# The first range of tokens routed one step earlier in pass 2, and the first expert tiles loaded, turned and scaled inside it

## The chip, the cores and the metric

The kernel runs on one core of a Trainium2 chip. The metric is the device time of one execution in microseconds; for the kernel before it is the median of three runs, 1087.93 us (1086.52 to 1091.54).

## The reference, cut to what matters

A graph layer over 6250 nodes of 256 channels, in fp32:

```python
xn = layernorm(x)
x = x + gnn(xn, edges) + mix(xn)       # mix: linear attention, sigmoid gate, projection
x = x + ffn(layernorm(x))              # 8 experts, top 2 of each token

# ffn
probs = softmax(xt @ Wr + br)
top_p, top_idx = top_k(probs, 2);  weights = top_p / sum(top_p)
h = gelu((layernorm(xt) * ln_g[e] + ln_b[e]) @ W1[e] + b1[e])
y = h @ W2[e] + b2[e]
out = sum over the token's two experts of weight * y
```

## The kernel before, in words

Tokens lie in 49 tiles of 128. Pass 1 (to about 190 us) makes the projections, the keys and the attention context. Pass 2 runs over 14 units of four or three tiles (`UNITS`), and finishes the rows of x; the expert stage then runs over 105 slot tiles, each holding 128 rows of one expert (plus some empty ones).

**Pass 2.** Every engine runs the same loop over a step u, with its own instructions in a fixed order, and semaphores between them. In step u TensorE (lines 1386 to 1397) makes the gate products, `mixed(u)` and `proj(u - 1)`; ScalarE (663 to 683) the tanh of the gates, the squares of the new rows (`spreads`, line 629) and the scaling of whole units (`norms`, line 640); VectorE (1109 to 1134) `gated(u)` (line 951), the new rows of unit u - 1 (`new_rows`, line 960), and their spreads. Beside it VectorE works the gathered rows of the graph part in ten batches: `head_logits` (lines 841 to 847, waits for the gather), `head_mix` (855 to 865), `add_rows` (879, 880). The steps in which these stand are written out by hand in the tables `B_LOGITS`, `B_MIX`, `B_ADD` and, for ScalarE's exp of them, `B_ALPHA`. `SCALED[u]` says how many units have been scaled by the end of step u. GpSimd issues the gathers (457, 460) up to 257 us and the power functions that the spreads need (`inverse_spreads2`, line 410).

**Routing.** The tokens are routed in three ranges, tiles 0 to 10, 11 to 24 and 25 to 48. For a range VectorE picks the best expert (`first`, 999 to 1014, seven instructions and six more for range 0), the second best (`second`, 1016 to 1024, ending in a scan), TensorE counts positions (`counted`, 1371 to 1384), VectorE turns them into slot numbers (`place`, 1027 to 1055), and GpSimd scatters each row twice into the table of slots in DRAM (`scatter`, line 472), between its power functions by the list `AHEAD` (pairs of units and scatters). `tiles` (1074 to 1101) lists which expert and which slots each of the 105 tiles takes. The tables `FIRST`, `SECOND`, `COUNTED`, `PLACED`, `LISTED` hold the step of each for range 0. Its count stands in PSUM bank 2, those of ranges 1 and 2 in bank 0; bank 0 and 1 hold the gate products, 2 and 3 the mixed ones.

**The entry to the expert stage.** SP's queue issues all large transfers in program order (lines 298 to 332): the w2 loads of 1 MB (line 276), the store of each finished unit (311), and in step 13, behind the store of unit 12, it waits for the 22 scatters of range 0 (line 324), loads the rows of expert tiles 0 and 1 in four transfers each (line 294) and fetches the expert weights of tile 1 (line 285). In step 14 follow the store of unit 13, b2 (line 330), and the rows of tiles 2 and 3. A unit is scaled over the place that it was stored from, so `norms(u)` waits for the landing of its store (line 636). The rows of a tile are turned by VectorE (`turn`, line 1107) and scaled and shifted by ScalarE (`rows`, line 656). TensorE makes `hidden` (line 1406, 32 instructions), ScalarE the gelu (line 690), TensorE `second` (line 1417, 16 instructions), VectorE the result, and GpSimd adds it to the output (line 499). TensorE's order is hidden(0), hidden(1), second(0), the count of range 1, hidden(2), second(1), and so on by pairs.

ScalarE's last steps of the pass before:

```python
                if u == NU + 1:
                    act.wait_ge(l_f, 3 * 16)
                    act.wait_ge(s_list, 1)
                    rows(0, 0, expert(0))
                    rows(1, 1, expert(1))
                for v in range(SCALED[u - 1] if u else 0, SCALED[u]):
                    norms(v)
```

In the text T stands for the moment at which SP goes on behind its wait for the scatters of range 0.

Of the kernel before, what the change touches and what calls it, by code (L numbers as in the profile page):

```python
# [16 lines left out]
NE, HID = 8, 1024  # L17
# [23 lines left out]
def gps_layer(nc, x, edges, wk, wqT, wv, wgnn, attn, wproj, bproj, vecs, wg1, bg1, wg2,  # L41
# [7 lines left out]
    with ExitStack() as ctx:  # L49
# [159 lines left out]

        def pos_of(r):  # L210
            return bank[0] if r else bank[2]

        UNITS = [(t, min(t + 4, (g + 1) * GT)) for g in range(NG) for t in (g * GT, g * GT + 4)]
# [17 lines left out]
        BEFORE_GATHER = {8: 1, 9: 3}  # L231
        B_LOGITS, B_ALPHA, B_MIX = {0: 6, 2: 7, 4: 8, 5: 9}, {0: 5, 1: 6, 3: 7, 5: 8, 6: 9}, {0: 5, 1: 6, 3: 7, 5: 8, 6: 9}
        B_ADD = {2: 6, 4: 7, 8: 9, 9: NB}
# [3 lines left out]

        FIRST, SECOND, COUNTED, PLACED, LISTED = {6: 0}, {7: 0}, {7: 0}, {7: 0}, {10: 0}

# [3 lines left out]
        def gate_no(u, f):  # L243
            return 4 * (u // 2) + 2 * f + u % 2 + 1
# [7 lines left out]
        def _(sp):  # L252
# [45 lines left out]
            for u in range(NU + 1):  # L298
# [18 lines left out]
                if u == 11:  # L317
# [4 lines left out]
                    fetch_w1(0, 0)  # L322
                if u == 13:
                    sp.wait_ge(s_scat[0], 32 * RANGES[0][1])
                    load(0, 0, 0)
                    load(1, 1, 0)
                    fetch_w1(1, 1)
# [31 lines left out]
        def _(pool):  # L359
# [121 lines left out]

            AHEAD = [(7, 4), (8, 9), (9, 15), (10, 20), (11, 22)]
            done = 0
# [35 lines left out]
        def _(act):  # L519
# [143 lines left out]
            gates(0, 0)  # L663
            for u in range(NU + 2):
                if u < NU and u % 2 == 0:
                    gates(u // 2, 1)
                if u < NU - 1 and u % 2 == 1:
                    gates(u // 2 + 1, 0)
                if u in B_ALPHA:
                    alphas(B_ALPHA[u])  # L670
                if 1 <= u <= NU:
                    a, b = UNITS[u - 1]
                    for t in range(a, b):
                        spreads(t)
                if u == NU + 1:
                    act.wait_ge(l_f, 3 * 16)
                    act.wait_ge(s_list, 1)
                    rows(0, 0, expert(0))
                    rows(1, 1, expert(1))
                for v in range(SCALED[u - 1] if u else 0, SCALED[u]):  # L680
                    norms(v)
                if u in COUNTED:
                    odds(COUNTED[u])
# [26 lines left out]
            step_f(1, 1)  # L710
            odds(1)
            for t in range(2, 8):
                step_f(t, t % 2)
                if t == 6:
                    odds(2)
# [13 lines left out]
        def _(dve):  # L729
# [297 lines left out]
            def place(r):  # L1027
# [3 lines left out]
                dve.wait_ge(s_pos, r + 1)  # L1031
                nc.vector.tensor_copy(posb[:, 0:n * NE + NE], pos_of(r)[:, 0:n * NE + NE]).then_inc(s_posc, 1)
                dve.wait_ge(s_posc, r + 1)
# [75 lines left out]
            for u in range(NU + 2):  # L1109
                if u < NU:  # L1110
                    gated(u)
                if u in SECOND:
                    second(SECOND[u])
                if u == NU + 1:
                    turn(0, 0, 0)
                    turn(1, 1, 0)
                for v in range(SCALED[u - 1] if u else 0, SCALED[u]):
                    scaled2(v)
                if 1 <= u <= NU:
                    for t in range(*UNITS[u - 1]):  # L1120
                        new_rows(t)
                    scales2(u - 1)
                if u in B_MIX:
                    head_mix(B_MIX[u])
                if u in B_ADD:
                    add_rows(B_ADD[u])
                if u in B_LOGITS:
                    head_logits(B_LOGITS[u])
                if u in FIRST:
                    first(FIRST[u])  # L1130
                if u in PLACED:
                    place(PLACED[u])
                if u in LISTED:
                    tiles(LISTED[u])

            def result(t, u, h):
# [15 lines left out]
                nc.vector.tensor_scalar(yw[:, u, :], y1, wt[:, u, 1:2], None, ALU.mult).then_inc(f_yw, 1)  # L1152

            turn(2, 0, 1)
            turn(3, 1, 1)
            first(1)
            second(1)
            dve.wait_ge(l_b2, 16)
# [22 lines left out]
        def _(pe):  # L1181
# [138 lines left out]
            def gate(g, f):  # L1320
                for j in range(2):
                    u = 2 * g + j
                    n = (UNITS[u][1] - UNITS[u][0]) * P
                    rows = slice(j * GH, (j + 1) * GH)
                    if g or f:
                        pe.wait_ge(b_sg, gate_no(u, f - 1) if f else gate_no(u - 2, 1))
# [3 lines left out]
            def mixed(u):  # L1330
                a, b = UNITS[u]
                if u - 1 in COUNTED:
                    pe.wait_ge(s_posc, COUNTED[u - 1] + 1)
                g, j, n = a // GT, a % GT * P, (b - a) * P
# [36 lines left out]
            def counted(r):  # L1371
                a, b = RANGES[r]
                n = b - a
                pe.wait_ge(s_chosen, r + 1)
                at, of = pos_of(r), lambda v: v[:, 0:n * NE]
                tot, last = at[:, n * NE:n * NE + NE], of(incl).rearrange("p (e t) -> p e t", e=NE)[:, :, n - 1]
# [9 lines left out]
            for u in range(NU + 1):  # L1386
# [8 lines left out]
                if u in COUNTED:  # L1395
                    pe.wait_ge(b_og, 2 * u + 1)
                    counted(COUNTED[u])
# [107 lines left out]
```

## Time and profile before

| what | value |
|---|---|
| median of three runs | 1087.93 us (1086.52 to 1091.54) |
| the profiled execution, its own time | 1090.21 us |
| its span, first to last instruction | 1088.4 us |
| mean granted clock of TensorE | 0.977 |
| TensorE matmul busy | 1042.6 us (96%) |
| VectorE, ScalarE, GpSimd busy | 395.8, 503.9, 452.7 us (36%, 46%, 42%) |
| DMA | 191.85 MB, mean 176 GB/s |

The span is cut by the profile into busy time of each engine; matmul and weight load overlap. The expert stage fills the last two thirds of the span. The granted clock is given as a share of full speed: 1.00 is 2.4 GHz, 0.50 is 1.2 GHz. In the rows further down, the bracket at the end of a line of the timeline is the time that the engine sat idle before it and what ended that.

### The profile page before, as it was taken

To read this page: it belongs to the slowest core of one execution; us is meant where nothing else is said; L and a number is where in the kernel's file an instruction comes from. 1 tells how busy PE (TensorE), PEld (TensorE's weight loads), DVE (VectorE), ACT (ScalarE), POOL (GpSimd) and SP (SyncE) were. 2 spreads that over 40 slices of the span, in tenths; PEclk is the share of its full clock that TensorE was granted. 3 is DMA by queue.
4 is the path that set the end of the run, shared out by engine and by line. 5 is a ranking of instruction groups with operands and counts; after the bars stand their busy time and mean duration, and the time that the engine had idled before them with its cause. 6 is when DMAs were issued, how large, how long until landed. Compare 5 with 4: busy or idle time off the path is not lost.

```text
span 1088.4 us, 25575 instructions
## 1 busy us (share of the span) xinstructions
PE 1042.6 (96%) x6224; PEld 908.1 (83%) x6225; DVE 395.8 (36%) x1370; ACT 503.9 (46%) x1418; POOL 452.7 (42%) x377
## 2 busy tenths in 40 slices
PE   7999989888997999999999999999999999999996
PEld 5667868454556999999999999999999999999995
DVE  4562586567664553222222222222222222222221
ACT  2666541225676454444444444444444444444441
POOL 2644768785561776666224222221222222112222
PEclk9999999789898999999999999999999999999998
DMA  9233112344376988888777766666766666776662
GB/s 291 89 111 101 47 50 56 121 150 148 137 250 200 259 248 239 246 245 247 193 193 205 206 179 181 188 190 193 192 187 185 180 182 186 192 193 191 187 180 32
DMA packets 145415, 191.85 MB, mean 176 GB/s; under 512 B 92160, under 2 KB 125312, under 8 KB 130784
## 3 DMA queue, kind: packets, MB, share of 16 engines
q1 hardware_dynamic: 104880, 155.68, 46.3%
q0 software_dynamic: 24128, 35.42, 14.3%
q10 hardware_dynamic: 16368, 0.30, 1.2%
q8 instruction: 16, 0.26, 0.1%
q14 instruction: 23, 0.19, 0.1%
HBM read 149.25 MB, written 42.09 MB: 176 GB/s over the span
## 4 chain that ended last, share of the span: by engine, by line
PE 77%; POOL 10%; issue 4%; DVE 4%; DMA 3%; ACT 1%; SPq 1%; POOLq 0%; ACTq 0%; DVEq 0%
PE bank L1406 34%; PE bank L1417 33%; PE bank L1194 8%; POOL RING L457 4%; POOL RING L460 3%; POOL slots L472 2%; POOL KX L410 1%; PE bank L1189 1%; DMA RING<-al_table,edges_i 1%; DMA al_table<-KX 1%; DMA slots<-X,KX 1%; DVE RING L861 1%; SPq L294 0%; DMA X<-x_in 0%; DVE X L879 0%
## 5 line engine op out<-in xcount | busy, mean ns | idle before, releaser
L1417 PE MATMUL bank<-KX,HGT 128*128 x1680 | 379.9, 379 | 2.6 <-ACT HGT L690 2.6
L499 POOL DMA_INDIRECT rows_out<-RING,GM x105 | 163.4, 1556 | 481.1 <-DMA rows_out<-RING,GM 421.0
L690 ACT ACTIVATE HGT<-bank,GM 128x128 f32<-128x128 f32 x840 | 228.6, 383 | 284.9 <-PE bank L1406 284.8
L1417 PEld LDWEIGHTS bank<-KX,HGT 128*128 128x128 f32 x1680 | 311.3, 190 | 40.8 <-issue 2.8
L1141 DVE TENSOR_TENSOR RING<-bank,KX 128x256 f32<-128x256 f32 x105 | 44.6, 425 | 535.1 <-PE bank L1417 522.6
L1406 PEld LDWEIGHTS bank<-RING,GM 128*128 128x128 f32 x1696 | 199.6, 194 | 10.0 <-issue 7.4
L1406 PE MATMUL bank<-RING,GM 128*128 128x128 f32 x1696 | 200.1, 277 | 7.0 <-issue 7.0
L1406 PEld LDWEIGHTS bank<-RING,X 128*128 128x128 f32 x1664 | 193.8, 192 | 2.9 <-issue 0.4
L1406 PE MATMUL bank<-RING,X 128*128 128x128 f32 x1664 | 194.3, 275 | 0.2 <-DMA X<-w_in 0.2
L656 ACT ACTIVATE RING<-RING,GM 128x128 f32<-128x128 f32 x210 | 105.4, 604 | 104.0 <-issue 102.3
L472 POOL DMA_INDIRECT slots<-X,KX x98 | 96.8, 987 | 32.4 <-issue 23.9
L1194 PE MATMUL bank<-wa,KX 128*128 128x373 f32 x196 | 68.9, 491 | 0.0
L457 POOL DMA_INDIRECT RING<-xt_table,edges_i x49 | 55.7, 1136 | 23.0 <-issue 13.6
L460 POOL DMA_INDIRECT RING<-al_table,edges_i x49 | 56.2, 1147 | 14.9 <-issue 14.9
L1194 PE MATMUL bank<-KX 128*128 128x512 f32 (+2 forms) x116 | 52.1, 598 | 1.9 <-DVE KX L951 1.9
L1194 PEld LDWEIGHTS bank<-wa,KX 128*128 128x128 f32 x196 | 36.2, 196 | 18.1 <-issue 1.7
L1107 DVE STREAM_TRANSPOSE RING<-RING 128x256 f32<-128x256 f32 x105 | 46.0, 438 | 13.1 <-DMA RING<-slots 13.1
L1194 PEld LDWEIGHTS bank<-KX 128*128 128x128 f32 x116 | 23.8, 215 | 29.0 <-issue 19.2
L1194 PEld LDWEIGHTS bank<-wpx,KX 128*128 128x128 f32 x196 | 36.7, 190 | 13.5 <-issue 7.1
L1194 PE MATMUL bank<-wpx,KX 128*128 128x265 f32 x196 | 46.6, 389 | 0.0
L1315 PE MATMUL bank<-X,KX 128*128 128x258 f32 x196 | 44.6, 391 | 1.5 <-ACT KX L606 1.5
L1315 PEld LDWEIGHTS bank<-X,KX 128*128 128x128 f32 x196 | 38.2, 195 | 7.8 <-issue 1.7
(241 smaller groups left out, 805.2 us busy)
## 6 DMA issues: line engine op xcount, KB each, us to landing
GM<-w_in SPq DMA_DIRECT2D x53, 1024.0 KB
X<-w_in SPq DMA_DIRECT2D x52, 1024.0 KB
RING<-slots SPq DMA_DIRECT2D x420, 32.0 KB
KX<-w_in SPq DMA_DIRECT2D x8, 1024.0 KB, 5.4
xt_table<-KX SPq DMA_DIRECT2D x7, 1036.0 KB, 4.7
X<-x_in SPq DMA_DIRECT2D x6, 896.0 KB, 11.1
rows_out<-X SPq DMA_DIRECT2D x7, 512.0 KB, 3.1
rows_out<-X SPq DMA_DIRECT2D x7, 384.0 KB, 3.2
```

The lines of the kernel that those rows point to most:

```text
L457: nc.gpsimd.indirect_dma_start(out=ring[:, s, 0:ROW], out_offset=None, in_=xt_table, in_offset=bass.IndirectOffsetOnAxis(ap=edges_i[:, 2 * ...
L460: nc.gpsimd.indirect_dma_start(out=ring[:, s, ROW:TAB], out_offset=None, in_=al_table, in_offset=bass.IndirectOffsetOnAxis(ap=edges_i[:, 2 ...
L472: nc.gpsimd.indirect_dma_start(out=slots[:, :], out_offset=bass.IndirectOffsetOnAxis(ap=slot_i[:, t, k:k + 1], axis=0), in_=x4[:, t, :], i ...
L499: nc.gpsimd.indirect_dma_start(out=out, out_offset=bass.IndirectOffsetOnAxis(ap=idx[:, u:u + 1], axis=0), in_=yw[:, u, :], in_offset=None, ...
L656: last = nc.scalar.activation(dst, src, ACT.Identity, scale=flng_sb[:, ds(e + k * NE, 1)], bias=flnb_sb[:, ds(e + k * NE, 1)])
L690: last = nc.scalar.activation(hidT[:, u, c * P:(c + 1) * P], bank[4 + 2 * u + c // HC][:, ds(c % HC * P, P)], ACT.Gelu, bias=b1_sb[:, ds(e ...
L1107: nc.vector.transpose(xq[:, u, :], xr[:, u, :]).then_inc(f_x, 1)
L1141: nc.vector.tensor_tensor(y1, bank[1 + u][:, 0:C], b2_all[:, ds(e * C, C)], ALU.add).then_inc(f_y1, 1)
L1194: mm = nc.tensor.matmul(out, lhs(k), rhs(k), start=(k == 0), stop=(k == NK - 1))
L1315: mm = nc.tensor.matmul(bank[4 + f][:, 0:2 + C], kall[:, t * C + f * P:t * C + (f + 1) * P], xe[:, t, 0:2 + C], start=(t == 0), stop=(t == ...
L1406: mm = nc.tensor.matmul(bank[4 + 2 * u + c // HC][:, c % HC * P:(c % HC + 1) * P], w1_tile[u][:, k * HID + c * P:k * HID + (c + 1) * P], x ...
L1417: mm = nc.tensor.matmul(bank[1 + u][:, 0:C], hidT[:, u, c * P:(c + 1) * P], w2_all[:, ds(e * (2 * HC * C) + c * C, C)], start=(c == 0), st ...
```

## The change

Range 0 is routed one step earlier: first, second, count and place stand in steps 5, 6, 6 and 6 where they stood in 6, 7, 7 and 7, and `AHEAD` scatters along. The logits and the mix of the last gathered batch (9) go one step back (steps 6 and 7 where they were in 5 and 6), with ScalarE's exp. The count of range 0 stands in bank 0, and the gate product of the next group, not the mixed product of unit 8, waits for its copy. SP asks for the scatters and loads the rows of expert tiles 0 and 1 in step 12, behind the store of unit 11. VectorE turns these rows, and ScalarE scales them, in step 14, ahead of the last unit's new rows and squares. The last unit (13) is scaled behind the second gelu. VectorE makes first(1) and second(1) ahead of the turns of tiles 2 and 3.

```diff
--- before.py
+++ after.py
@@ -207,9 +207,6 @@
         by_tile = slots[:, :].rearrange("(t p) c -> t p c", p=P)
         by_chunk = slots[:, 0:C].rearrange("(t b i) (j c) -> t j b i c", b=32, i=4, j=4)
 
-        def pos_of(r):
-            return bank[0] if r else bank[2]
-
         UNITS = [(t, min(t + 4, (g + 1) * GT)) for g in range(NG) for t in (g * GT, g * GT + 4)]
         NU = len(UNITS)
         SUBS = [(0, 2), (2, 5)] + [(a, a + 4) for a in range(5, NT, 4)]
@@ -229,13 +226,13 @@
         A2_LOGITS, A2_ALPHA, A2_MIX = {4: 2, 9: 3, 12: 4}, {4: 2, 9: 3, 12: 4}, {2: 1, 5: 2, 10: 3}
         A2_ADD = {11: 1}
         BEFORE_GATHER = {8: 1, 9: 3}
-        B_LOGITS, B_ALPHA, B_MIX = {0: 6, 2: 7, 4: 8, 5: 9}, {0: 5, 1: 6, 3: 7, 5: 8, 6: 9}, {0: 5, 1: 6, 3: 7, 5: 8, 6: 9}
+        B_LOGITS, B_ALPHA, B_MIX = {0: 6, 2: 7, 4: 8, 6: 9}, {0: 5, 1: 6, 3: 7, 5: 8, 7: 9}, {0: 5, 1: 6, 3: 7, 5: 8, 7: 9}
         B_ADD = {2: 6, 4: 7, 8: 9, 9: NB}
 
         SCALED = [0, 0, 0, 0, 1, 3, 3, 4, 5, 7, 9, 10, 11, 12, 13, 14]
 
 
-        FIRST, SECOND, COUNTED, PLACED, LISTED = {6: 0}, {7: 0}, {7: 0}, {7: 0}, {10: 0}
+        FIRST, SECOND, COUNTED, PLACED, LISTED = {5: 0}, {6: 0}, {6: 0}, {6: 0}, {10: 0}
 
         def stored(b, j):
             return 16 * len([v for v in range(NU) if UNITS[v][0] < b and v % 2 == j])
@@ -320,7 +317,7 @@
                         sp.dma_start(t, a).then_inc(l_f, 16)
                     sp.wait_ge(s_list, 1)
                     fetch_w1(0, 0)
-                if u == 13:
+                if u == 12:
                     sp.wait_ge(s_scat[0], 32 * RANGES[0][1])
                     load(0, 0, 0)
                     load(1, 1, 0)
@@ -479,7 +476,7 @@
                     nc.gpsimd.indirect_dma_start(out=slots[:, :], out_offset=bass.IndirectOffsetOnAxis(ap=pad_i[:, e:e + 1], axis=0),
                                                  in_=blank, in_offset=None).then_inc(s_scat[2], 16)
 
-            AHEAD = [(7, 4), (8, 9), (9, 15), (10, 20), (11, 22)]
+            AHEAD = [(6, 1), (7, 6), (8, 11), (9, 16), (10, 22)]
             done = 0
             for units, upto in AHEAD:
                 inverse_spreads2(units)
@@ -661,24 +658,25 @@
                 return act.value_load(te[0:1, ds(t, 1)], min_val=0, max_val=NE - 1)
 
             gates(0, 0)
-            for u in range(NU + 2):
+            for u in range(NU + 1):
                 if u < NU and u % 2 == 0:
                     gates(u // 2, 1)
                 if u < NU - 1 and u % 2 == 1:
                     gates(u // 2 + 1, 0)
                 if u in B_ALPHA:
                     alphas(B_ALPHA[u])
+                if u == NU:
+                    act.wait_ge(l_f, 3 * 16)
+                    act.wait_ge(s_list, 1)
+                    rows(0, 0, expert(0))
+                    rows(1, 1, expert(1))
                 if 1 <= u <= NU:
                     a, b = UNITS[u - 1]
                     for t in range(a, b):
                         spreads(t)
-                if u == NU + 1:
-                    act.wait_ge(l_f, 3 * 16)
-                    act.wait_ge(s_list, 1)
-                    rows(0, 0, expert(0))
-                    rows(1, 1, expert(1))
-                for v in range(SCALED[u - 1] if u else 0, SCALED[u]):
-                    norms(v)
+                if u <= NU:
+                    for v in range(SCALED[u - 1] if u else 0, SCALED[u]):
+                        norms(v)
                 if u in COUNTED:
                     odds(COUNTED[u])
 
@@ -709,6 +707,7 @@
             behind(0, 0)
             step_f(1, 1)
             odds(1)
+            norms(NU - 1)
             for t in range(2, 8):
                 step_f(t, t % 2)
                 if t == 6:
@@ -1029,7 +1028,7 @@
                 n = b - a
                 by_t = lambda v: v[:, 0:n * NE].rearrange("p (t e) -> p t e", e=NE)
                 dve.wait_ge(s_pos, r + 1)
-                nc.vector.tensor_copy(posb[:, 0:n * NE + NE], pos_of(r)[:, 0:n * NE + NE]).then_inc(s_posc, 1)
+                nc.vector.tensor_copy(posb[:, 0:n * NE + NE], bank[0][:, 0:n * NE + NE]).then_inc(s_posc, 1)
                 dve.wait_ge(s_posc, r + 1)
                 pos3 = posb[:, 0:n * NE].rearrange("p (e t) -> p t e", e=NE)
                 for k in range(2):
@@ -1111,7 +1110,7 @@
                     gated(u)
                 if u in SECOND:
                     second(SECOND[u])
-                if u == NU + 1:
+                if u == NU:
                     turn(0, 0, 0)
                     turn(1, 1, 0)
                 for v in range(SCALED[u - 1] if u else 0, SCALED[u]):
@@ -1151,10 +1150,10 @@
                 dve.wait_ge(f_wt, t + 1)
                 nc.vector.tensor_scalar(yw[:, u, :], y1, wt[:, u, 1:2], None, ALU.mult).then_inc(f_yw, 1)
 
+            first(1)
+            second(1)
             turn(2, 0, 1)
             turn(3, 1, 1)
-            first(1)
-            second(1)
             dve.wait_ge(l_b2, 16)
 
             beside = {0: (place, 1), 1: (tiles, 1), 3: (first, 2), 4: (second, 2), 6: (place, 2), 7: (tiles, 2)}
@@ -1322,6 +1321,9 @@
                     u = 2 * g + j
                     n = (UNITS[u][1] - UNITS[u][0]) * P
                     rows = slice(j * GH, (j + 1) * GH)
+
+                    if j == 0 and f == 0 and 2 * g - 2 in COUNTED:
+                        pe.wait_ge(s_posc, COUNTED[2 * g - 2] + 1)
                     if g or f:
                         pe.wait_ge(b_sg, gate_no(u, f - 1) if f else gate_no(u - 2, 1))
                     nc.tensor.matmul(bank[j][:, 0:n], wg2_sb[rows, f * P:(f + 1) * P], HGT[rows, g, 0:n],
@@ -1329,8 +1331,6 @@
 
             def mixed(u):
                 a, b = UNITS[u]
-                if u - 1 in COUNTED:
-                    pe.wait_ge(s_posc, COUNTED[u - 1] + 1)
                 g, j, n = a // GT, a % GT * P, (b - a) * P
                 for f in range(NK):
                     if u >= 1:
@@ -1372,7 +1372,7 @@
                 a, b = RANGES[r]
                 n = b - a
                 pe.wait_ge(s_chosen, r + 1)
-                at, of = pos_of(r), lambda v: v[:, 0:n * NE]
+                at, of = bank[0], lambda v: v[:, 0:n * NE]
                 tot, last = at[:, n * NE:n * NE + NE], of(incl).rearrange("p (e t) -> p e t", e=NE)[:, :, n - 1]
                 nc.tensor.matmul(at[:, 0:n * NE], ones, of(incl), start=True, stop=False)
                 if r:
@@ -1393,7 +1393,7 @@
                 if u >= 1:
                     proj(u - 1)
                 if u in COUNTED:
-                    pe.wait_ge(b_og, 2 * u + 1)
+                    pe.wait_ge(b_sg, gate_no(u, 1))
                     counted(COUNTED[u])
 
             def hidden(t, i, u):
```

## Rows read from the trace of the kernel before

**Rows 1.** The page's part 5, groups of the expert stage on TensorE.

```profile
L1417 PE MATMUL bank<-KX,HGT 128*128 x1680 | 379.9, 379 | 2.6 <-ACT HGT L690 2.6
...
L1406 PE MATMUL bank<-RING,GM 128*128 128x128 f32 x1696 | 200.1, 277 | 7.0 <-issue 7.0
```

**Rows 2.** Timeline of TensorE: start us, us, engine line op out<-in xcount [idle before].

```profile
234.15 1.65 PE L1327 MATMUL bank<-HGT,wg_sb 64*128 64x384 f32 x2 [2.87 <-ACT wk_sb L623]
...
260.98 2.85 PE L1194 MATMUL bank<-KX 128*128 128x384 f32 x8 [1.92 <-DVE KX L951]
...
273.31 0.70 PE L1377 MATMUL bank<-KX 128*128 128x88 f32 x2 [4.66 <-DVE KX L1024]
...
318.04 6.43 PE L1194 MATMUL bank<-wpx,KX 128*128 128x265 f32 x28
331.48 5.82 PE L1406 MATMUL bank<-RING,GM 128*128 128x128 f32 x32 [7.00 <-issue]
337.50 3.81 PE L1406 MATMUL bank<-RING,X 128*128 128x128 f32 x32 [0.20 <-DMA X<-w_in]
343.95 3.72 PE L1417 MATMUL bank<-KX,HGT 128*128 x16 [2.64 <-ACT HGT L690]
...
348.77 3.82 PE L1406 MATMUL bank<-RING,GM 128*128 128x128 f32 x32
```

**Rows 3.** Windows: stretch, us, TensorE busy (count), granted clock, DMA share, GB/s.

```profile
234.20:240.00 5.80, 5.80 (x7) 0.50 0.46 146
261.00:268.60 7.60, 7.60 (x28) 1.00 0.55 190
273.30:281.00 7.70, 7.69 (x15) 0.50 0.20 68
331.50:335.60 4.10, 4.10 (x19) 0.50 0.78 216
```

**Rows 4.** Timeline of VectorE: logits, first(0), gated(7), the scan, two turns.

```profile
259.49 0.17 DVE L841 TENSOR_TENSOR HGS<-RING 128x16 f32<-128x16 f32 x1 [2.25 <-DMA RING<-al_table,edges_i]
...
267.17 0.07 DVE L1004 MEMSET KX<- 128x8 f32 x1
...
270.06 0.55 DVE L951 SCALAR_TENSOR_TENSOR KX<-wk_sb,bank 128x384 f32<-128x384 f32 x1
...
272.83 0.34 DVE L1024 TENSOR_TENSOR_SCAN KX<-HGS,KX 128x88 f32<-128x88 f32 x1
...
332.28 0.45 DVE L1107 STREAM_TRANSPOSE RING<-RING 128x256 f32<-128x256 f32 x1 [3.06 <-DMA RING<-slots]
...
342.11 0.45 DVE L1107 STREAM_TRANSPOSE RING<-RING 128x256 f32<-128x256 f32 x1 [9.14 <-DMA RING<-slots]
```

**Rows 5.** Timeline of GpSimd: the first scatter.

```profile
280.11 1.05 POOL L472 DMA_INDIRECT slots<-X,KX  x1 [1.93 <-DVE X L1055]
```

**Rows 6.** The chain of waits: start us, us, what: the last scatter of range 0.

```profile
316.56 6.57 DMA slots<-X,KX
```

**Rows 7.** Timeline of SP's queue, issues of DMAs.

```profile
316.78 0.40 SPq L311 DMA_DIRECT2D rows_out<-X  x1
...
331.49 0.36 SPq L285 DMA_DIRECT2D X<-w_in  x1
331.95 0.40 SPq L311 DMA_DIRECT2D rows_out<-X  x1
332.41 0.48 SPq L330 DMA_DIRECT2D KX<-b_in  x1
```

**Rows 8.** DMA issues, 320 to 350 us: out<-in, queue, count, size, us to landing.

```profile
KX<-b_in SPq DMA_DIRECT2D x1, 1024.0 KB, 8.9
...
rows_out<-X SPq DMA_DIRECT2D x1, 384.0 KB, 6.4
```

**Rows 9.** Timeline of ScalarE: units 12 and 13 scaled.

```profile
327.51 2.50 ACT L640 ACTIVATE X<-X,mv,KX 128x256 f32<-128x256 f32 x4
...
338.41 1.88 ACT L640 ACTIVATE X<-X,mv,KX 128x256 f32<-128x256 f32 x3 [4.53 <-issue]
```

## The prediction, on record before the change was run

> **What bounds the kernel now.** I read the page first, groups of part 5. The expert stage (105 tiles, line 1406 then line 1417) has no gap: of its 1680 second-product matmuls the engine sat idle 2.6 us in all, and of the first products 7.0 and 0.2 us, all three at the entry to the stage [rows 1, 2]. So from the third tile's first product at 348.77 us to the end TensorE works back to back, and what the change is worth is how much earlier that point comes. Next TensorE in order of time through the second pass: the reader is to see where it stood (in brackets): 2.87 us before line 1327, 1.92 before 1194, 4.66 before 1377 (the count of range 0), and 7.00 and 2.64 at the entry [rows 2]. Then its granted clock in the stretches behind these waits [rows 3]: after the 4.66 us wait it was at the lower of its two levels (0.50, 1.2 GHz) for 7.7 us, after the 7.00 us wait for 4.1 us. Half of each slow stretch is lost: 3.85 and 2.1 us. The wait of 1.92 us left the clock up, and so did that of 2.64 by the length of the product behind it (3.72 us); the one of 2.87 and the longer ones brought it down.
>
> **Part 1: range 0 routed a step earlier.** VectorE ended head_mix of batch 8 at 257.24 and stood 2.25 us for the gather of batch 9 [rows 4]; unit 6 then reached its gate late and TensorE stood 1.92 us. Then, a step later, first(0) (267.17 to 270.06, 2.89 us), gated(7) and second(0) (270.06 to 273.17, 3.11 us) kept TensorE waiting 4.66 us in front of the count [rows 2, 4]. Now first(0) stands where the gather was awaited: 257.24 + 2.89 = 260.13, as late as before for gated(6) (260.23). The logits of batch 9 (four instructions, 0.74 us) and its mix go one step back, when the rows have long landed: no wait. The move of second(0) is no gain by itself: gated(6) is 512 wide (1.20 us against 0.94), so the scan ends at 260.13 + 3.11 + 0.26 = 263.50 and the count starts at 263.64, while TensorE is through with its projection at 259.06: a wait of 4.58 us. It replaces two, 1.92 and 4.66. The lower clock follows it too; its price is bounded by 2.1 and 3.85 us [rows 3], the second being the same count after the same wait, the first another kind of matmul. I take the middle, 3.0. Before: 1.92 + 4.66 + 3.85 = 10.4; after: 4.58 + 3.0 = 7.6. The rest of the pass has TensorE busy to 324.47 [rows 2], so **the pass ends 2.8 us earlier** (bounds 2.0 and 3.7). The counts now use bank 0, so gate(4, 0) and no longer mixed(8) waits for place(0)'s copy: that copy runs at 267, the gate is due at 270 behind a slow mixed(7): nothing. If it came late, unit 8's gate would, and each us of it would be a us.
>
> POOL starts its 22 scatters behind place(0), 280.11 before [rows 5], some 270 after; with four spreads between they took 37 us, to 317.5, and from 270 that gives some 308. The landing took 6.6 us from the last issue [rows 6], beside weight transfers: 307 + 6.6 = 313.6 is no later than the place where SP now asks for it.
>
> **Part 2: the rows of tiles 0 and 1.** SP waited for the scatters behind the store of unit 12 and went on at 323.14 [rows 6]. Now the wait stands behind the store of unit 11 (316.78 + 0.40 = 317.18 [rows 7]), 2.8 earlier by part 1: **T = 314.4**, 8.75 us earlier. Everything that SP does there moves with it: eight row loads and the fetch of expert weights for tile 1, issued at T + 8.35 (331.49 - 323.14), turns at T + 5.6 and T + 9.1 (332.28 [rows 4]). New is what stands behind: the last load of w2 (1 MB) and the store of unit 12 wait in SP's order until T + 8.8 and T + 9.3; before they went ahead of the row loads.
>
> TensorE's first product of the experts needs the last unit's rows, which VectorE takes behind both turns: T + 9.1 + 0.45 (turn) + 0.3 (scaled2) + 1.3 (three rows) + 0.15 = 325.7, against 331.48: 5.8 us earlier. It still follows a wait of 4 us, so the slow start stays (5.82 us), and the two first products end near 325.7 + 9.8 = 335.5.
>
> **Part 3: the last unit's scaling.** Before, ScalarE's chain was: store of unit 13 landed 6.4 us behind its issue [rows 8] at 338.4, three scalings 1.88 us [rows 9], table load and eight gelus to 343.95, when the second product started: 3.66 us behind the scalings. The change takes these three scalings (and their wait for the store) behind the second gelu, where ScalarE has about 3.5 us to spare: 1.88 and the load of the exp table, nothing. But the scaling of **unit 12** (four rows, 2.50 us [rows 9]) stays ahead of the first gelu and waits for the store of unit 12. What does that store wait for? Rows of before: the expert weights issued at 331.49 landed at 337.50 (6.0 us), the 384 KB store issued 0.46 behind them at 338.4, the 1 MB of b2 issued at 332.41 at 341.3 [rows 2, 7, 8]. So what is queued behind lands behind: 0.9 us for 384 KB, 2.9 us for 1 MB. Now the store of unit 12 (512 KB, 1.2 us) is behind the 1 MB fetch and the 1 MB of w2: T + 8.35 + 6.0 + 2.9 + 1.2 = T + 18.45 = 332.85. Scalings to 335.35, second product at 335.35 + 3.66 = **339.0**, against 343.95: 4.95 us earlier. In one line: -8.75 (T) + 3.2 (18.45 against 15.25 for the store then waited for) + 0.6 (four rows for three).
>
> Between the first products' end (335.5) and 339.0 TensorE stands 3.5 us; waits of 2.9 us and more brought the clock down [rows 2, 3]. The second product was at 2.4 GHz before (3.72 us behind a 2.64 us wait [rows 2]); the price is 2.1 to 3.85 us, and I take 2.1, the one of matmuls of this kind. Net **-4.95 + 2.15 = -2.8 us**.
>
> Others in the stretch: first(1) and second(1), for range 0 2.89 + 2.17 us, stand now ahead of turns 2 and 3: done by 336, and the turns wait for their loads behind b2 until about 337.5: nothing, the rows of tile 2 being needed at 344. The fetch for tile 2 queues behind these loads and lands near 341 to 343: nothing, by one us.
>
> The Trainium skill (DMA: Bandwidth & Descriptors, Anatomy of one DMA) gives a DMA some 2.0 us and its bytes at 436 GB/s: 3.2 us for the store of unit 12. By that alone it would land before ScalarE asks for it, and the sum would be that of the second rival below. In the trace the 384 KB store behind 1 MB took 6.4 us, twice that rule's figure.
>
> **Against the measured times.** The profiled execution took 1090.21 us (span 1088.4), 2.3 above the median 1087.93; the difference of -2.8 is taken off the median: **1085.1 us**. A measurement of this kernel tells 0.5% (5.4 us) from no change.
>
> **The rivals.**
> Forecast, 0.48: store of unit 12 late and a slow second product, -2.8 us, own range -5.5 to 0.
> No slow clock, 0.20: the same chain, but the first products end later (their own slow stretch may last to 3.85 us of loss) and the wait stays below some 2.6 us. -4.95 us, 1083.0.
> Clean, 0.15: the store lands by 327, when ScalarE is through with the rows of tiles 0 and 1 and the last squares; then the first gelu follows the first product at once and the second product starts at 335.6: -8.4 us, 1079.5. For it: no row shows two loads of 1 MB ahead of a store, so the queueing is carried over from one case. Against it: the row loads issued behind b2 landed behind it as well (turn at 342.11, after 9.14 us of waiting [rows 4]).
> Slower, 0.12: the DMA engines mix what is queued, so that the store lands only with the store of unit 13 and b2: 2.9 MB behind the fetch at 353 KB/us, 8.3 us, T + 22.65 = 337.05; second product at 343.2, and 2.1 to 3.85 us slow behind it: +1.4 to +3.1 us, 1090.2. It decides from a landing 12.8 us behind the issue of the fetch (10.1 forecast). For it: these transfers run on the same engines, and the last scatter took 6.6 us among them.
> The loads are not earlier, 0.05: the last scatter lands as late as before (323) and T stays, since POOL's spreads tie it to the pass. Then only part 1 is left, less what store 12 loses: 0 us. Against it: the 37 us from 270.
>
> **How the numbers follow.** Likeliest -2.8: 1085.1. The range takes in the clean case (1079.5) and all but the worst of the slower one: 1079 to 1090. Faster by over 0.5% (below 1082.5): the clean case, a third of the one with no slow clock, the tail of the forecast: 0.24. Slower by over 0.5%: both slow stretches at their dearest and the late store together, 0.03. Same 0.73.
>
> **What would show it.** TensorE: one wait of about 4.6 us before line 1377 near 259, no 1.9 us wait before line 1194, and slow products after it; the pass ending near 321.7; the first expert product near 325.7; a wait of 3 to 4 us before line 1417 near 339, with the granted clock at 0.5 behind it. ScalarE: line 640 waiting near 327 to 333 for the store of unit 12. SP: row loads from about 315.4. A second product at 336 with no wait would make the queue argument wrong; a landing after 335.6 would bring the slower case; a pass ending within 1 us of 324.5 would make part 1 wrong.

## The result and the profile after

The kernel after takes 1086.14 us (median of 20 runs, 1083.68 to 1088.53), the kernel before, run beside it, 1089.63 us (20 runs, 1086.52 to 1091.78). The ratio is 0.9969 (95% interval 0.996 to 0.9977): 3.4 us faster (2.5 to 4.4), where -2.8 us was predicted.

The profiled execution of after took 1086.83 us, span 1085.0, mean granted clock 0.976. Two things have to be known before its rows are set beside those of before. The first is a shift ahead of the change: `proj(5)`, up to which both kernels issue the same instructions on the engines that lead there, ended at 254.18 + 2.85 = 257.03 on TensorE, against 259.06 before. In the profiled executions of the variants below the same end lies anywhere from 254.93 to 259.21, and no run shows what sets it. So 2.0 us of any difference between the two profiles behind that point are taken off here ("net"). The second is the clock: of the 20 executions of after, seven had a mean granted clock of 0.976 and a median of 1086.6 us, and twelve had 0.979 and 1085.4 us; the profiled one has 0.976.

TensorE of after, to be read beside [rows 2] (start us, us, engine, line, operation, out<-in, count, idle before and what ended it); line numbers differ from those of before by up to 3:

```profile
254.18 2.85 PE L1193 MATMUL bank<-wpx,KX 128*128 128x265 f32 x12
261.71 0.69 PE L1377 MATMUL bank<-KX 128*128 128x88 f32 x2 [4.68 <-DVE KX L1023]
...
262.98 5.47 PE L1193 MATMUL bank<-KX 128*128 128x384 f32 x8
...
313.42 6.43 PE L1193 MATMUL bank<-wpx,KX 128*128 128x265 f32 x28
323.77 6.79 PE L1406 MATMUL bank<-RING,GM 128*128 128x128 f32 x32 [3.92 <-DVE X L959]
330.39 3.74 PE L1406 MATMUL bank<-RING,X 128*128 128x128 f32 x32
337.75 6.61 PE L1417 MATMUL bank<-KX,HGT 128*128 x16 [3.62 <-ACT HGT L688]
...
345.23 3.82 PE L1406 MATMUL bank<-RING,GM 128*128 128x128 f32 x32
```

The lines show three waits and what follows each. The two waits of 1.92 and 4.66 us in the pass are one of 4.68; the mixed product behind it took 5.47 us, where the same eight matmuls took 2.85 us before. The first expert product starts at 323.77 (before 331.48) and takes 6.79 us. The second product starts at 337.75 (before 343.95), behind a wait of 3.62 us for 2.64, and takes 6.61 us for 3.72. The third first product, from which on TensorE works back to back, starts at 345.23 for 348.77.

The granted clock in these stretches, to be read beside [rows 3] (stretch, us, TensorE busy and count, clock, DMA share, GB/s):

```profile
261.70:269.00 7.30, 7.29 (x18) 0.53 0.15 54
...
323.80:330.00 6.20, 6.20 (x29) 0.50 0.99 340
...
337.80:343.80 6.00, 6.00 (x15) 0.51 0.29 53
```

All three waits are followed by the lower level (0.50 is 1.2 GHz), the third one new: the second product of before ran at 2.4 GHz.

What the second product waited for stands on ScalarE:

```profile
331.58 2.52 ACT L637 ACTIVATE X<-X,mv,KX 128x256 f32<-128x256 f32 x4 [6.91 <-issue]
334.12 1.28 ACT L688 ACT_TABLE_LOAD   x1
...
342.57 1.86 ACT L637 ACTIVATE X<-X,mv,KX 128x256 f32<-128x256 f32 x3
```

It stood 6.91 us ahead of the scaling of unit 12, whose rows lie in memory that the unit's store still reads. Only then come the table and the gelus. The last row is unit 13's scaling, moved behind the second gelu, where it delays nothing. SP's queue and the DMA issues (size in KB, us to landing) say why it stood:

```profile
312.28 0.40 SPq L308 DMA_DIRECT2D rows_out<-X  x1
313.48 6.58 SPq L291 DMA_DIRECT2D RING<-slots  x8
320.83 0.36 SPq L282 DMA_DIRECT2D X<-w_in  x1
321.24 0.43 SPq L273 DMA_DIRECT2D KX<-w_in  x1
321.78 2.36 SPq L308 DMA_DIRECT2D rows_out<-X  x2
324.19 0.48 SPq L327 DMA_DIRECT2D KX<-b_in  x1
```

```profile
KX<-w_in SPq DMA_DIRECT2D x1, 1024.0 KB, 8.7
...
rows_out<-X SPq DMA_DIRECT2D x2, 384.0 KB, 6.1
rows_out<-X SPq DMA_DIRECT2D x1, 512.0 KB, 9.7
```

The store of unit 12 is the 512 KB one. It is issued at 321.78, 0.95 us behind the fetch of the expert weights of tile 1 and directly behind 1 MB of w2, and lands 9.7 us later, at 331.5, where ScalarE goes on. The Trainium skill (DMA: Bandwidth & Descriptors, Anatomy of one DMA) has a fit for DMAs that GpSimd issues, 2.0 us and the bytes at 436 GB/s. Taken over to this store of SP's, it gives an estimate of 3.2 us. The row is three times that; the first experiment shows what a store with nothing large ahead of it takes.

VectorE, to be read beside [rows 4]: `first(0)` begins where head_mix of batch 8 ends, both halves of `gated(6)` follow it, and the scan ends at 261.56, 0.15 us ahead of the count.

```profile
255.16 0.07 DVE L1003 MEMSET KX<- 128x8 f32 x1
...
258.19 1.28 DVE L950 SCALAR_TENSOR_TENSOR KX<-KX,bank 128x512 f32<-128x512 f32 x2
...
261.22 0.34 DVE L1023 TENSOR_TENSOR_SCAN KX<-HGS,KX 128x88 f32<-128x88 f32 x1
```

### The profile page after: what moved, and what is told of

The parts are those of the page before. It is cut to its first block, busy times and chain, and to the rows that moved or that the text cites. A ratio compares the mean times of both kernels' runs of the same rounds, so it can differ in the third digit from the quotient of the medians.

```text
span 1085.0 us, 25575 instructions
## 1 busy us (share of the span) xinstructions
PE 1043.8 (96%) x6224; PEld 910.9 (84%) x6225; DVE 394.6 (36%) x1370; ACT 503.6 (46%) x1418; POOL 452.3 (42%) x377
## 4 chain that ended last, share of the span: by engine, by line
PE 83%; POOL 5%; DVE 4%; issue 3%; DMA 3%; ACT 1%; SPq 1%; POOLq 0%; ACTq 0%; DVEq 0%
PE bank L1406 34%; PE bank L1417 33%; PE bank L1193 12%; POOL RING L454 3%; POOL RING L457 3%; PE bank L1329 1%; PE bank L1188 1%; DMA RING<-al_table,edges_i 1%; DMA al_table<-KX 1%; DVE RING L860 1%; SPq L291 0%; DMA X<-x_in 0%; DVE X L878 0%; DMA rows_out<-RING,GM 0%; DVE RING L862 0%
```

## The experiments

Each was timed beside the kernel before (1090.77 us for experiments 1 to 4, 1089.14 for 5 to 8, 1089.37 for 9); ratios are against it. The change itself stands at 0.9969. Where an expectation says e1 or e5, it means experiment 1 or 5; its e8 is experiment 7.

**1. The store ahead of the weights.** If the store of unit 12 is late because it is queued behind 2 MB, it lands early when issued first, and the wait, the slow second product and nothing else go.

```diff
-                    if b % GT == 0:
+                    if b % GT == 0 and u != NU - 1:
...
                     sp.dma_start(out_t[:, a:b, :], xe[:, a:b, 2:2 + C]).then_inc(b_outd[(u - 1) % 2], 16)
+                if u == NU - 1:
+                    fetch_w1(1, 1)
+                    load_w2(NE - 1)
...
                     load(1, 1, 0)
-                    fetch_w1(1, 1)
```

> The changed kernel with SP issuing the store of unit 12 ahead of the two loads of 1 MB (weights of expert tile 1, last of w2) instead of behind them. Theory (queue): the store lands about 4 us behind its issue instead of 9.7, unit 12 is scaled without a wait, the first gelu follows the first product, and the 3.62 us wait in front of line 1417 and the slow clock behind it are gone; then the rows and weights of tile 2 are the next limit, near 339 to 340 us against 345.2. 5 to 6 us under the changed kernel: ratio to before 0.991 to 0.993. Rival (the second product waits for the last of w2, or for the first gelu's own chain): the wait stays within 1 us, ratio 0.997.

Measured: 1080.65 us (6 runs), ratio 0.9914 (0.9897 to 0.9931). The DMA issue of the store, then TensorE:

```profile
rows_out<-X SPq DMA_DIRECT2D x1, 512.0 KB, 3.6
```

```profile
331.84 3.72 PE L1419 MATMUL bank<-KX,HGT 128*128 x16 [0.18 <-ACT HGT L690]
...
337.82 3.81 PE L1408 MATMUL bank<-RING,GM 128*128 128x128 f32 x32 [1.25 <-issue]
```

The same 512 KB landed in 3.6 us for 9.7. Here the trace and the 3.2 us that were worked out above from the Trainium skill nearly agree. The store also goes out earlier, at 317.79 for 321.78, of which 1.9 us are left when the ends of `proj(5)` (254.93 and 257.03) are set against each other. The second product follows its first products after 0.18 us, at 2.4 GHz. What was saved, 3.4 us of wait and 2.9 us of slow clock less a new wait of 1.25 us at the third first product, is 5.1 us by these rows, and the ratios put it at 6 us, as expected. This kernel is faster than before and than after, by intervals that don't overlap.

**2. The cause from the other side.** The order of transfers is left, and ScalarE no longer scales unit 12 ahead of the gelu, so it need not wait for the store.

```diff
-                if u <= NU:
+                if u < NU:
                     for v in range(SCALED[u - 1] if u else 0, SCALED[u]):
                         norms(v)
...
             odds(1)
+            norms(NU - 2)
             norms(NU - 1)
```

> The changed kernel with unit 12 scaled behind the second gelu too, the DMAs as they are. Theory (queue): no wait in front of the first second product, as above; but seven scalings (4.4 us) and the exp table load (1.3 us) then stand ahead of the rows of tile 3, so up to 2 us of a wait before the fourth first product. 3 to 5 us under the changed kernel: ratio 0.992 to 0.994. Rival (w2 or the gelu's chain): no gain at the second product, and the seven scalings cost up to 2 us: ratio 0.997 to 0.999.

Measured: 1082.29 us (6 runs), 0.9931 (0.9912 to 0.995), as expected.

```profile
332.17 3.71 PE L1418 MATMUL bank<-KX,HGT 128*128 x16 [0.18 <-ACT HGT L688]
...
338.48 3.81 PE L1407 MATMUL bank<-RING,GM 128*128 128x128 f32 x32 [1.58 <-issue]
...
346.60 3.84 PE L1407 MATMUL bank<-RING,X 128*128 128x128 f32 x32 [0.85 <-ACT RING L653]
```

The same wait is gone with the store as late as it was (9.9 us from issue to landing). With the first experiment this settles the chain: a late store, a scaling ahead of the gelu, a wait, a slow product; either link cut frees the rest. Seven scalings in one place (4.50 us) cost a small wait at 346.60, which the first version does not have.

**3. The routing alone** (part 1; the row loads, the turns, and the scalings of the rows and of unit 13 stand where they stood before).

```diff
-                if u == 12:
+                if u == 13:
                     sp.wait_ge(s_scat[0], 32 * RANGES[0][1])
...
-                if u == NU:
+                if u == NU + 1:
...
-            norms(NU - 1)
...
-            first(1)
-            second(1)
             turn(2, 0, 1)
             turn(3, 1, 1)
+            first(1)
+            second(1)
```

> The kernel before with the routing of range 0 one step up, and nothing else of the change. Theory: pass 2 ends 2.6 us earlier and all behind it follows, with no new wait: ratio 0.997 to 0.9977, so that nearly the whole measured gain is this part and the earlier loads gave back what they won. Rival (the routing is worth nothing, the gain is in the earlier loads): ratio 0.9995 to 1.0005.

Measured: 1087.54 us (12 runs), 0.9974 (0.9962 to 0.9987), or -2.8 us (-1.4 to -4.1), as expected.

```profile
263.42 0.70 PE L1375 MATMUL bank<-KX 128*128 128x88 f32 x2 [4.61 <-DVE KX L1021]
```

```profile
327.49 6.25 PE L1404 MATMUL bank<-RING,GM 128*128 128x128 f32 x32 [7.00 <-issue]
...
340.68 6.46 PE L1415 MATMUL bank<-KX,HGT 128*128 x16 [3.36 <-ACT HGT L687]
```

Alone, this part gains nearly what the whole change does. "No new wait" did not hold in this execution: a first product waits 7.00 us as before, but the second product waits 3.36 us where before it waited 2.64, and it is slow (6.46 us for 3.72).

**4. The other parts without the routing.**

```diff
-        FIRST, SECOND, COUNTED, PLACED, LISTED = {5: 0}, {6: 0}, {6: 0}, {6: 0}, {10: 0}
+        FIRST, SECOND, COUNTED, PLACED, LISTED = {6: 0}, {7: 0}, {7: 0}, {7: 0}, {10: 0}
...
-            AHEAD = [(6, 1), (7, 6), (8, 11), (9, 16), (10, 22)]
+            AHEAD = [(7, 4), (8, 9), (9, 15), (10, 20), (11, 22)]
```

(with batch 9 and the count's bank as before).

> The changed kernel with the routing of range 0 in its old steps and bank; the loads, turns and scalings where the change puts them. Theory: SP then stands in front of the row loads until the scatters land near 323 us, as before, with the last of w2 and the store of unit 12 now behind the loads; the store lands near 341, the first second product starts near 348 against 344, and slowly: 4 to 7 us over the kernel before, ratio 1.004 to 1.0065. Rival (the store is not what is waited for): no slower than before, ratio 0.998 to 1.0.

Measured: 1095.29 us (11 runs), 1.0035 (1.002 to 1.0049): slower than before by 3.8 us, a little less than expected.

```profile
333.86 6.33 PE L1408 MATMUL bank<-RING,GM 128*128 128x128 f32 x32 [9.26 <-DVE X L962]
...
347.35 6.38 PE L1419 MATMUL bank<-KX,HGT 128*128 x16 [3.59 <-ACT HGT L691]
```

The parts don't add up: alone -2.8 and +3.8 us, together -3.4. With late scatters, SP stands in step 12 and holds all that is queued behind, and the last unit's rows stand behind the turns on VectorE: TensorE waits 9.26 us. The scatters landed at 321.1, though, and not near 323: the last took 4.4 us from its issue where before it took 6.57. The early routing is what makes the early loads bearable, worth 7.2 us to them.

**5 and 6. Idle products against the slow clock.** Products whose result nobody reads fill the waits: six ahead of the first second product (5); the same, eight ahead of the count and seven ahead of the first expert product (6).

```diff
+            for i in range(6):
+                nc.tensor.matmul(bank[3][:, 0:C + LX], ident[:, :], wpx[:, 0, :], start=True, stop=True)
             pe.wait_ge(s_list, 1)
```

> The changed kernel with six idle products (identity by 265 columns, some 2.7 us together, result unused) on TensorE in the wait in front of the first second product. Theory (the wait brings the clock down): the granted clock stays at 1.00, the second product takes 3.7 us for 6.61, and all behind it is 2.9 us earlier: ratio 0.993 to 0.9955. Rival (the product is slow for another reason, such as its operands' transfers): still 6 to 6.6 us, ratio 0.9965 to 0.9975.

> The changed kernel with idle products in all three long waits: eight ahead of the count of range 0, seven ahead of the first expert product, six ahead of the first second product. Theory: no slow stretch; pass 2 ends 3.5 us earlier, T and the store with it, and the second product takes 3.7 us: 6.4 us under the changed kernel, ratio 0.990 to 0.992. The 3.1 us that the first expert product gains are not seen, since the store sets what comes next. Rival (the clock's price is not on the path): no more than e5's gain.

Measured: 1083.9 us (7 runs), 0.9959 (0.9944 to 0.9974), and 1084.53 us (7 runs), 0.9955 (0.9938 to 0.9972). Experiment 5 lies between its theory and its rival, and its interval reaches into both; 6 missed its theory and gained no more than 5 within the intervals, as its rival says. TensorE and a window of 5, then TensorE of 6:

```profile
331.49 2.85 PE L1427 MATMUL bank<-wpx,ident 128*128 128x265 f32 x12
336.70 5.40 PE L1417 MATMUL bank<-KX,HGT 128*128 x16 [2.37 <-ACT HGT L688]
```

```profile
336.70:342.00 5.30, 5.30 (x17) 0.68 0.35 61
```

```profile
263.32 0.46 PE L1377 MATMUL bank<-KX 128*128 128x88 f32 x2 [0.81 <-DVE KX L1023]
...
323.13 3.84 PE L1408 MATMUL bank<-RING,GM 128*128 128x128 f32 x32 [0.97 <-DVE X L959]
...
336.70 6.36 PE L1419 MATMUL bank<-KX,HGT 128*128 x16 [3.48 <-ACT HGT L688]
```

Where they fill a wait down to a remainder below 1 us they work: no slow count, a first product of 3.84 us for 6.79. At the second product they don't: in 5 a wait of 2.37 us was left and the product still took 5.40 us. That this is 1.2 us less than in after can't be put down to the idle products: in experiment 7, with none and behind a wait of 5.27 us, the same product took 5.40 us as well. In 6 the first products ended at 330.54, 3.6 us earlier than in after (though `proj(5)` had ended 1.9 us later), but the store sets when the second product starts, so the gain turned into a wait of 3.48 us, behind which it is slow again. What is won ahead of a transfer that is late anyway comes back as a wait.

**7. The count one step later**, in free columns of bank 1, so that its answer is ready and TensorE never waits for the scan.

```diff
-        FIRST, SECOND, COUNTED, PLACED, LISTED = {5: 0}, {6: 0}, {6: 0}, {6: 0}, {10: 0}
+        FIRST, SECOND, COUNTED, PLACED, LISTED = {5: 0}, {6: 0}, {7: 0}, {7: 0}, {10: 0}
...
+            return bank[0] if r else bank[1][:, 384:512]
...
-                    pe.wait_ge(b_sg, gate_no(u, 1))
+                    pe.wait_ge(b_sg, gate_no(u + 2, 0))
                     counted(COUNTED[u])
```

(The mix of batch 9 and the first scatter go a step later too.)

> The changed kernel with the count and the place of range 0 one step later again (second stays in step 6), in bank 1, and the mix of batch 9 in step 8. Theory: TensorE then waits some 1.7 us for unit 6's gate and 2 us for the copy, both too short to bring the clock down, for one wait of 4.68 and its slow stretch; pass 2 ends 4 to 6 us earlier. But GpSimd's 22 scatters begin no earlier, so T moves by 1 to 3 us only: ratio 0.994 to 0.996. Rival (T and the entry follow the pass in full): ratio 0.991 to 0.993. Rival (the wait is the same wherever the count stands): 0.997.

Measured: 1086.57 us (12 runs), 0.9981 (0.9967 to 0.9995): no better than the change, a miss.

```profile
259.12 2.85 PE L1196 MATMUL bank<-KX 128*128 128x384 f32 x8 [1.69 <-DVE KX L953]
...
269.44 0.91 PE L1332 MATMUL bank<-HGT,wg_sb 64*128 64x384 f32 x2 [1.02 <-DVE KX L1034]
...
284.00 1.12 PE L1332 MATMUL bank<-HGT,wg_sb 64*128 64x512 f32 x2
285.77 0.91 PE L1332 MATMUL bank<-HGT,wg_sb 64*128 64x384 f32 x2 [0.65 <-ACT wk_sb L623]
...
302.05 2.15 PE L1332 MATMUL bank<-HGT,wg_sb 64*128 64x512 f32 x4 [1.20 <-ACT KX L623]
...
336.98 5.40 PE L1420 MATMUL bank<-KX,HGT 128*128 x16 [5.27 <-ACT HGT L691]
```

The wait of 4.68 us and its slow clock are gone, and short waits for VectorE and ScalarE stand in their place further on. From the end of `proj(5)` to the end of the pass it took 319.37 - 257.42 = 61.95 us, against 319.85 - 257.03 = 62.82 in after. So of some 8 us (4.68 and about 3.3 of slow clock) only 0.9 reached the end of the pass. Of the rest, 4.6 us went to the four waits of these rows, one of them (1.69) the wait that the change had removed, and 1.8 us to gate products that a wait now parts: twice, two and two of them take 1.12 and 0.91 us, where four together take 1.12. With its own wait gone, TensorE soon waits for the other engines. And what did reach the end of the pass met the store of unit 12, late as before (10.1 us), as a wait of 5.27 us ahead of the second product. (This execution took 1085.01 us, 1.6 under the median of its kernel.)

**8. Count later, store first, and the row loads of tiles 2 and 3 ahead of b2 together.**

```diff
+                if u == NU - 1:
+                    fetch_w1(1, 1)
+                    load_w2(NE - 1)
...
+                    load(2, 0, 1)
+                    load(3, 1, 1)
                     sp.wait_ge(b_proj, NT)
                     sp.dma_start(b2_all, b2).then_inc(l_b2, 16)
-                    load(2, 0, 1)
-                    load(3, 1, 1)
```

> e8 with the store of unit 12 ahead of the two loads of 1 MB as in e1, and the rows of tiles 2 and 3 ahead of b2. Theory: e1's gain and e8's add, and the 1.25 us that the third first product waited in e1 go: 8 to 11 us under the changed kernel, ratio 0.987 to 0.990. Rival: b2 now lands later and the first result, and with it the add and the turns, wait for it; ratio 0.990 to 0.993.

Measured: 1083.67 us (12 runs), 0.9952 (0.9934 to 0.997), worse than the first experiment by 4 us, and outside both the theory and its rival: a miss.

```profile
340.61 5.44 PE L1411 MATMUL bank<-RING,GM 128*128 128x128 f32 x32 [3.36 <-ACT RING L658]
```

```profile
KX<-b_in SPq DMA_DIRECT2D x1, 1024.0 KB, 5.3
```

```profile
324.51 7.19 SPq L294 DMA_DIRECT2D RING<-slots  x8
331.75 0.59 SPq L334 DMA_DIRECT2D KX<-b_in  x1
333.12 0.35 SPq L285 DMA_DIRECT2D GM<-w_in  x1
```

The third first product now waits 3.36 us and is slow. The row names ScalarE's scaling of rows (L658), but that of tile 2 had ended at 333.51, 7 us earlier: the releaser must be another. In the kernel this product waits for three things, the scaled rows of tile 2, the gelu of tile 0 (it ended at 332.36) and the weights of tile 2. Only the weights are left. They were asked for at 333.12, behind b2, and the product began 3.6 us behind the landing of b2 (331.75 + 5.3 = 337.05); where the same product waited in experiments 1, 2 and 9 it began 3.7 to 4.0 us behind it. That b2 held the weights is read from these rows and wasn't tried by itself.

**9. Store first and idle products ahead of the two waits that are left.**

```diff
+                if u == NU - 1:
+                    fetch_w1(1, 1)
+                    load_w2(NE - 1)
...
+                    for i in range(8):
+                        nc.tensor.matmul(bank[0][:, 0:C + LX], ident[:, :], wpx[:, 0, :], start=True, stop=True)
...
+            for i in range(7):
+                nc.tensor.matmul(bank[3][:, 0:C + LX], ident[:, :], wpx[:, 0, :], start=True, stop=True)
             pe.wait_ge(b_x2, NT)
```

> The kernel is the one with the store of unit 13's predecessor (unit 12) ahead of the two 1 MB weight loads, with eight idle products ahead of the count of range 0 and seven ahead of the first expert product. If the lower clock behind these two waits costs what its rows show (3.5 us behind the count's wait, 2.9 us behind the first expert product's wait) and idle products keep it up there, the pass ends some 2 to 2.5 us earlier and the first product takes 3.8 us for 6.7; but the third first product needs the weights and rows of tile 2, whose times are set by SP's queue and not by TensorE, so part of it turns into a longer wait there: 1 to 3 us less than the version with the store first alone (ratio 0.9914 there), 0.989 to 0.9905. Rival: the third first product is bound by SP's queue altogether; then its wait grows from 1.25 us by all that is gained, it may start at the lower clock itself, and the ratio is no better than 0.991, perhaps 0.993.

Measured: 1078.36 us (6 runs), 0.9896 (0.9874 to 0.9917), as expected; the interval holds the rival's 0.991 too.

```profile
258.05 3.74 PE L1400 MATMUL bank<-wpx,ident 128*128 128x265 f32 x16
262.81 0.46 PE L1379 MATMUL bank<-KX 128*128 128x88 f32 x2 [1.03 <-DVE KX L1025]
...
322.32 3.84 PE L1410 MATMUL bank<-RING,GM 128*128 128x128 f32 x32 [0.79 <-DVE X L961]
...
329.97 3.72 PE L1421 MATMUL bank<-KX,HGT 128*128 x16 [0.23 <-ACT HGT L690]
...
336.46 3.81 PE L1410 MATMUL bank<-RING,GM 128*128 128x128 f32 x32 [1.76 <-ACT RING L655]
```

No wait over 1.76 us is left in this stretch, and no slow product. It is the fastest version that was run, 11.3 us under before by its ratio; its lead of 2 us over the first experiment is within the two intervals and not settled.

## Why the prediction was right, and where its sizes were off

**The bound** (the entry to the expert stage). Held: from the third first product to the end of the span it took 739.6 us before, 739.8 after, 740.0 in the first experiment and 740.3 in the last. All differences but 0.7 us at most lie ahead of that point.

**Part 1, the wait.** 4.58 us forecast, 4.68 measured, and the 1.92 us wait is gone.

**Part 1, the clock.** 3.0 us was taken between 2.1 and 3.85; the count and the mixed product behind it took 6.66 us (261.71 to 268.37) against 3.45 in the last experiment (262.81 to 266.26), a loss of 3.2 us, or 3.3 with the gate product. In other executions the same stretch took 5.1 us (experiments 2 and 5) and 5.5 us (3), a loss of 1.6 to 2.1 us, so 3.0 fitted this execution and is no fixed price. The end of the pass came 4.6 us earlier, net 2.6, against 2.8; the routing alone gave 2.8 us.

**Part 2.** SP passed the scatters without a wait and issued the row loads at 313.48 (forecast 315.4, less the shift of 2.0 that is 313.4). That there was no wait is in part luck. GpSimd sent the last scatter at 307.88, net 309.9, where the prediction had 307:

```profile
307.88 0.96 POOL L469 DMA_INDIRECT slots<-X,KX  x1 [0.30 <-issue]
```

With the 6.6 us to landing that the prediction took, it would have come at 314.5, 1.8 us after SP asked for it at 312.7. It landed within 4.8 us instead.

The first expert product came 7.7 us earlier, net 5.7, against 5.8.

**Part 3, the store.** It landed 10.65 us behind the issue of the fetch (forecast 10.1), and the second product followed the end of the scaling by 3.65 us (3.66). The second product came 6.2 us earlier, net 4.2, against 4.95: a half us of the difference is the store's, the rest small ones on SP and ScalarE.

**Part 3, the clock: the term that was mis-sized.** The prediction took 2.1 us from the stretch at 331.50 before, the last product of this kind that had been slow. The product took 6.61 - 3.72 = 2.9 us more, and from its start to the third first product it was 7.48 us for 4.82, 2.7 us more, where the sum has 2.15. The price is not a property of the product: the first expert product behind a wait of 7.00 us lost 2.0 us in before and 2.4 in experiment 3, 3.0 behind one of 3.92 in after, 1.6 behind one of 4.03 in experiment 5. A range was the right form, but 2.1 was not its lower end, and a point in it stayed a guess.

**The sum.** By the rows of this pair of executions the point from which TensorE is gapless came 3.5 us earlier, net 1.5, 1.3 less than forecast: 0.8 from the start of the second product and 0.5 from the clock behind it. Over 20 runs of each the gain is 3.4 us, and the two profiled executions differ by the same 3.4 us in their own times (1090.21 and 1086.83). So 2.0 us of the profiled difference stand ahead of the change. If they are chance, other executions gain more behind that point than this pair did; if not, the gain has a part that the prediction lacks. The two kernels with the old routing have the two latest ends of `proj(5)`, 259.06 and 259.21 (experiment 4), but experiment 6 with the new routing has 258.93, so the runs leave this open. The chain that was forecast is the one in the rows, with the sizes above; that the total came within 0.6 us of 2.8 is partly luck.

**The rivals.** No slow clock: the third stretch ran at 0.51, so it fell. Clean: it fell in this kernel, and its mechanism, a store that lands at once, came true as soon as the store stood ahead of the weights (-9.4 us in experiment 1, forecast -8.4). Slower: the store landed 10.65 us behind the fetch, short of the 12.8 from which it would have decided; the side that is slower exists, though by another mechanism, when the early loads come without the early routing (experiment 4). Loads not earlier: fell, they went out at 313.48 for 324.14.

## What to carry to other kernels

A store that someone waits for goes ahead of the bulk loads on its queue, not behind them, though it is the smaller by far: here that order alone was worth 6 us, the whole change 3.4. Before a wait is shortened on the engine that bounds the kernel, look for what sets the end of the next one; where that is a transfer or another engine, the gain comes back as a wait, and a wait of two or three us may come with a slow product behind it. Parts of a change that hang on each other have to be tried apart and together, since their times don't add.

## What the runs showed of the hardware

- Behind a wait of 2.37 us ahead of the second product the clock was down (0.68 in the window behind it), with idle products just ahead of that wait, where behind one of 2.64 us in before it was not (3.72 us for the product). The length of the wait alone does not tell.
- The onset differs between executions as well: in experiment 2 the count behind a wait of 4.47 us ran at full speed (0.43 us for its first two matmuls, 0.69 in after), and the clock fell behind it.
- One 512 KB store took 9.3 to 10.1 us behind 2 MB on its queue (six kernels, 9.7 in after) and 3.6 to 3.8 us ahead of them (three). The Trainium skill (DMA: Bandwidth & Descriptors, Queues, rings and completion order) has the descriptors of a ring consumed in order, which fits these numbers.
- Idle products (eight of them 3.74 us, 0.47 us each) cost nothing where they fit into a wait; they kept the clock up in four of four places where the remainder was at most 1.03 us, and in neither where it was 2.37 or 3.48 us.
